# State space stage: step sizes ahead of the convolutions, logs spread ahead of the gate products

## The chip, the cores and the metric

The kernel runs on all 8 cores of one Trainium2 chip. The batch of 32 images is split, 4 images to a core, and every core runs the same program on its own images with the same weights; nothing is exchanged between cores. The metric is the device time in microseconds of the slowest core.

## The reference, cut to what matters

The whole is a vision tower of four layers, each an attention-like block and a feed-forward block with a residual around each. The change touches one block only, the state space block of the third layer (`L2_attn`), for sequences of 37 tokens with 256 channels:

```
h = h + _L2_attn_ref(_layernorm(h, axis=-1), ...)

zxBCdt = x @ in_proj_w.T
z  = zxBCdt[..., :D_INNER]                          # 512
xc = zxBCdt[..., D_INNER:2 * D_INNER]               # 512
Bm = zxBCdt[..., 2 * D_INNER:2 * D_INNER + N_HEADS] # 8 step sizes
Cm, dtm = ...                                       # 64 and 64, the gates B and C
dt = jax.nn.softplus(Bm + dt_bias)
xc = jax.nn.silu(_depthwise_causal_conv(xc, conv_w, conv_b))   # 4 taps
a_bar = jnp.exp(dt * A[None, None, :])              # A = -exp(A_log)
# scan: h = a_bar * h + B x;  y = C h
y = y + xh * D_param[None, None, :, None]
y = y.reshape(B_sz, L, D_INNER) * jax.nn.silu(z)
return _rms_norm(y, norm_w) @ out_proj_w.T
```

The kernel does the scan over tokens as products: with the running sum L of the logs `dt * A`, y is a matrix W of each head times x, where W at a pair of tokens is the exponential of a difference of two L, masked to earlier tokens, times the product of the gates C and B (called G).

## The kernel before, in words

A core holds its 4 sequences of 37 tokens as 148 columns (`COLS`), or as 2 tiles (`TILES`) of 74 rows (`ROWS`). The program is a row of stages, one function each, written by hand for each engine: the order of the lines in an engine's block is the order of its queue, and semaphores (`then_inc`, `wait_ge`) tie the engines together. There is no planner. `keep_warm(n)` (lines 128 to 132) issues n products of a tile of zeros on TensorE; such fillers have no use but to keep TensorE busy, and each shows as two instructions.

The stage around the change is `state_space` (line 1220). In the kernel before its order is as follows.

TensorE normalises and turns its input, then projects (line 1285): the 8 step sizes into bank 6, four blocks of x into banks 0 to 3, the gates B and C into banks 4 and 5. Then it projects z for the first tile into bank 7 (`project_z(0)`, line 1297, products on line 1290). It waits for the logs, turns them (line 1300), and spreads them: for each tile and half of the heads, a mask (line 1307) and four products (line 1310) into one of banks 0 to 3, after all six copies of the projections (`kept`). Then come the gate products G (line 1315), z of the second tile, three fillers, the turning of x (line 1325), the y products (line 1333), and for each tile three fillers and the turning of y (line 1342). The output products (line 1348) and three fillers end the stage.

ScalarE makes the step sizes' softplus (bias on line 1369, Abs, Exp and Ln on lines 1371, 1374 and 1377; `soft` counts them), with the copies of the projections (line 1361) between and after them. Then, with the negated logs as bias, it takes eight exponentials of a tile (line 1385), copies G (line 1389), takes the other eight, loads another table (line 1390), and runs Silu on the four convolved blocks (line 1393) and on z (line 1396), with the copies of the turned x (line 1398) between.

VectorE convolves block after block (`convolve(k)`, lines 1414 and 1418, one and three instructions). Its queue before has convolutions 0 and 1, then the step sizes (lines 1432 and 1434), the scan that sums the logs (line 1437), the negated logs (line 1440), convolutions 2 and 3, the products W with G (line 1449), x with the skip weights (line 1452), and for each tile y plus the skip (line 1456) and times z (line 1460). The end is the norm and the residual (lines 1462 and 1467). GpSimd takes only the root of the norm (line 1474). SyncE issues the two loads `l3a` and `l3f` at the start of the stage, for later stages.

The next stage begins with a norm of its own, and on TensorE with 11 fillers.

Of the kernel before, what the change touches and what calls it, by code (L numbers as in the profile page):

```python
# [162 lines left out]
def tile_cols(t):  # L163
    return slice(t * ROWS, (t + 1) * ROWS)
# [1055 lines left out]
def state_space(nc, m, dram):  # L1220
# [4 lines left out]
    KI = DI // 128  # L1225
    TAPS = 4
    HALF = H // 2
    with m.scope() as ctx:
# [24 lines left out]
        S = {n: m.sem("l2a_" + n) for n in (  # L1253
            "zeroed", "rounded", "ones_set", "ones_cut", "exp_a", "dt_made", "dt_kept", "dt_step", "soft", "logs_ready", "logs_turned",
            "negL_kept", "made", "kept", "convolved", "x_ready", "z_made", "z_kept", "logs_spread", "e_made", "g_made",
            "g_kept", "w_made", "x_turned", "x_kept", "y_made", "skipped", "y_summed", "y_ready", "squared", "held", "rooted",
            "y_turned", "yT_kept", "out_done", "added")}
# [7 lines left out]
        jobs = [(wx, 128 * k, 128, xc[:, k, :]) for k in range(KI)] + [(wB, 0, NS, BT[:, :]), (wC, 0, NS, CT[:, :])]  # L1265
        G_tiles = lambda x: x.rearrange("p (t n) -> p t n", t=TILES)[:, :, :ROWS]

        def over_rows(h):

            return m.ident[:, h:h + 1].broadcast_to([128, ROWS])  # L1270

        with m.block() as block:
            @block.sync
            def _(sp):
                m.load(sp, "l3a")
                m.load(sp, "l3f")

            @block.tensor
            def _(pe):
                norm.tensor(pe)  # L1280
                m.wait_loaded(pe, "l2a", "rows16")

                def project(out, w, col, M):
                    for k in range(KD):
                        mm = nc.tensor.matmul(out, w[:, k, col:col + M], m.xT[:, k, :], start=(k == 0), stop=(k == KD - 1))
                    return mm

                def project_z(t):
                    for k in range(KD):
                        mm = nc.tensor.matmul(m.ps[:ROWS, Z_BANK[t], :], m.xT[:, k, tile_cols(t)], wz[:, k, :],  # L1290
                                              start=(k == 0), stop=(k == KD - 1))
                    mm.then_inc(S["z_made"], 1)

                project(m.ps[:H, DT_BANK, :COLS], wdt, 0, H).then_inc(S["dt_made"], 1)
                for j, (w, col, M, _) in enumerate(jobs):
                    project(m.ps[:M, j, :COLS], w, col, M).then_inc(S["made"], 1)
                project_z(0)
                pe.wait_ge(S["logs_ready"], 1)
                for t in range(TILES):
                    mm = nc.tensor.transpose(m.ps[:ROWS, LOGS_BANK, t * H:(t + 1) * H], logs[:H, tile_cols(t)], m.ident[:H, :H])  # L1300
                mm.then_inc(S["logs_turned"], 1)
                pe.wait_ge(S["rounded"], 2)
                pe.wait_ge(S["kept"], len(jobs))
                for t in range(TILES):
                    for half in range(2):
                        bank = 2 * t + half
                        nc.tensor.matmul(m.ps[:ROWS, bank, :HALF * ROWS], ident[:, :], causal[:, :],
                                         start=True, stop=False, skip_group_check=True)
                        for j in range(HALF):
                            mm = nc.tensor.matmul(m.ps[:ROWS, bank, j * ROWS:(j + 1) * ROWS], over_rows(HALF * half + j),  # L1310
                                                  logs[:, tile_cols(t)], start=False, stop=(j == HALF - 1),
                                                  skip_group_check=True)
                        mm.then_inc(S["logs_spread"], 1)
                for t in range(TILES):
                    mm = nc.tensor.matmul(G_tiles(m.ps[:ROWS, G_BANK, :])[:, t, :], BT[:, tile_cols(t)], CT[:, tile_cols(t)],
                                          start=True, stop=True)
                mm.then_inc(S["g_made"], 1)
                project_z(1)
                pe.wait_ge(S["negL_kept"], 1)
                m.keep_warm(3, LOGS_BANK)  # L1320
                pe.wait_ge(S["x_ready"], KI)
                pe.wait_ge(S["e_made"], H)
                for t in range(TILES):
                    for k in range(KI):
                        mm = nc.tensor.transpose(m.ps[:ROWS, x_bank(t), k * 128:(k + 1) * 128], xc[:, k, tile_cols(t)],
                                                 m.ident[:, :])
                    mm.then_inc(S["x_turned"], 1)
                pe.wait_ge(S["e_made"], TILES * H)
                for t in range(TILES):
                    pe.wait_ge(S["w_made"], 2 * t + 2)  # L1330
                    pe.wait_ge(S["x_kept"], t + 1)
                    for h in range(H):
                        mm = nc.tensor.matmul(m.ps[:ROWS, y_bank(t), h * 64:(h + 1) * 64], W[:, t, h, :],
                                              x_tok[:, t, h * 64:(h + 1) * 64], start=True, stop=True)
                    mm.then_inc(S["y_made"], 1)
                pe.wait_ge(S["g_kept"], 1)
                pe.wait_ge(S["z_kept"], TILES)
                for t in range(TILES):
                    m.keep_warm(3, LOGS_BANK)
                    pe.wait_ge(S["y_ready"], t + 1)  # L1340
                    for k in range(KI):
                        mm = nc.tensor.transpose(m.ps[:, yT_bank(t), k * ROWS:(k + 1) * ROWS], y[:, t, k * 128:(k + 1) * 128],
                                                 m.ident[:ROWS, :ROWS])
                    mm.then_inc(S["y_turned"], 1)
                for t in range(TILES):
                    pe.wait_ge(S["yT_kept"], t + 1)
                    for k in range(KI):
                        mm = nc.tensor.matmul(m.ps[:ROWS, OUT_BANK[t], :D], yT[:, t, k, :], wo[:, k, :],
                                              start=(k == 0), stop=(k == KI - 1))
                    mm.then_inc(S["out_done"], 1)  # L1350
                m.keep_warm(3, 0)

            @block.scalar
            def _(act):
# [3 lines left out]
                def keep_job(j):  # L1358
                    _, _, M, dst = jobs[j]
                    act.wait_ge(S["made"], j + 1)  # L1360
                    nc.scalar.activation(dst, m.ps[:M, j, :COLS], ACT.Copy).then_inc(S["kept"], 1)
# [45 lines left out]
            def _(dve):  # L1407
                norm.vector(dve)
                def seqs(x, k):
                    return x[:, k, :].rearrange("p (s t) -> p s t", t=T)  # L1410

                def convolve(k):
                    dve.wait_ge(S["kept"], k + 1)
                    nc.vector.tensor_scalar(conv[:, k, :], xc[:, k, :], conv_w[:, k, 3:4], conv_b[:, k:k + 1], ALU.mult,
                                            ALU.add).then_inc(S["convolved"], 1)
                    for shift in range(1, TAPS):
                        dve.wait_ge(S["convolved"], TAPS * k + shift)
                        nc.vector.scalar_tensor_tensor(seqs(conv, k)[:, :, shift:], seqs(xc, k)[:, :, :T - shift],
                                                       conv_w[:, k, 3 - shift:4 - shift], seqs(conv, k)[:, :, shift:],
                                                       ALU.mult, ALU.add).then_inc(S["convolved"], 1)  # L1420
# [3 lines left out]
                dve.wait_ge(S["ones_set"], 1)  # L1424

                nc.vector.memset(ones[:, 0:COLS:T], 0.0).then_inc(S["ones_cut"], 1)
                convolve(0)
                convolve(1)
                dve.wait_ge(S["soft"], 3)
                dve.wait_ge(S["exp_a"], 1)  # L1430
                dve.wait_ge(S["ones_cut"], 1)
# [4 lines left out]
                dve.wait_ge(S["zeroed"], 2)  # L1436
                nc.vector.tensor_tensor_scan(logs[:H, :], ones[:, :], dt[:, :], 0.0, ALU.mult,
                                             ALU.add).then_inc(S["logs_ready"], 1)
                dve.wait_ge(S["logs_turned"], 1)
                nc.vector.tensor_scalar(negL[:, :, :], m.ps[:ROWS, LOGS_BANK, :TILES * H].rearrange("p (t h) -> p t h", h=H),  # L1440
                                        -1.0, None, ALU.mult).then_inc(S["negL_kept"], 1)
                convolve(2)
                convolve(3)
                dve.wait_ge(S["g_kept"], 1)
# [1199 lines left out]
```

## Time and profile before

| what | us |
| --- | --- |
| median of 3 runs (lowest to highest) | 483.73 (483.56 to 484.07) |
| profiled execution, its own time | 484.86 |
| span of its slowest core, core 6 | 483.1 |
| spans of its eight cores | 477.3 to 483.1 |
| TensorE products busy on core 6 | 444.3 (92%) |
| VectorE, ScalarE, GpSimd busy on core 6 | 209.8, 188.4, 48.4 |

The span runs from the first to the last instruction of a core; the time of an execution has 1.76 us around it. Positions in the rows below are microseconds from the start of the core's span. PE is TensorE's products, PEld its weight loads, DVE VectorE, ACT ScalarE, POOL GpSimd and SP SyncE. PEclk is the granted clock of TensorE as a share of 2.4 GHz, and 0.50 is its other level, 1.2 GHz. L1437 is line 1437 of the kernel.

### The profile page before, as it was taken

How to read it: one execution, taken by the hardware profiler on the slowest of the kernel's cores; microseconds unless marked ns; L12 is line 12 of the kernel's file. 1: busy time of each engine (PE TensorE's matmuls, PEld its weight loads, DVE VectorE, ACT ScalarE, POOL GpSimd, SP SyncE). 2: the span in 40 equal slices, each digit the busy share in tenths (PEclk: the TensorE clock that was granted, in tenths of full speed). 3: DMA queues.
4: the chain of work that ended last, by engine and by line, in shares of the span. 5: the costliest groups of instructions: out<-in, count | busy, mean ns of one | idle time of the engine just before them, and what ended most of it. 6: DMA issues, size and time to landing. Idle time of an engine off the chain costs nothing. (4 is left out here: it accounts for less than half of the span.)

```text
span 483.1 us, 8570 instructions; the slowest of 8 cores (477.3 to 483.1 us)
## 1 busy us (share of the span) xinstructions
PE 444.3 (92%) x3374; PEld 401.2 (83%) x3374; DVE 209.8 (43%) x524; ACT 188.4 (39%) x429; POOL 48.4 (10%) x52
## 2 busy tenths in 40 slices
PE   7897989988989999999888879799999999999995
PEld 5655858975868889999877866789999999999995
DVE  1393553546454466324149654544333333233321
ACT  3103031126244243435153202685554645545440
POOL 1081000100040031000005310200000000000000
PEclk8999999899799899999999999799999999999999
DMA  7991098065000005867850000000040413400000
GB/s 215 304 330 46 17 304 294 1 192 184 0 1 1 1 1 180 282 236 245 256 197 1 1 0 1 0 1 1 1 175 1 175 39 138 171 5 1 2 1 13
DMA packets 7231, 48.53 MB, mean 100 GB/s; under 512 B 852, under 2 KB 1384, under 8 KB 1800
## 3 DMA queue, kind: packets, MB, share of 16 engines
q1 hardware_dynamic: 6996, 47.75, 29.6%
q8 instruction: 27, 0.44, 0.4%
q10 hardware_dynamic: 196, 0.24, 0.2%
q14 instruction: 12, 0.10, 0.1%
HBM read 47.83 MB, written 0.15 MB: 99 GB/s over the span
## 5 line engine op out<-in xcount | busy, mean ns | idle before, releaser
L2393 ACT ACTIVATE l3f_hid<-ps,l3f_mean_scale 128x512 f32<-128x512 f32 x64 | 44.3, 692 | 54.2 <-PE ps L2309 54.2
L2319 PE MATMUL ps<-l3f_combT,l3f_hid 128*128 128x37 f32 x512 | 61.4, 278 | 0.0
L2319 PEld LDWEIGHTS ps<-l3f_combT,l3f_hid 128*128 128x128 f32 x512 | 59.8, 192 | 0.0
L132 PE MATMUL ps<-warm 128*128 128x128 f32 x368 | 51.6, 291 | 5.7 <-PEq L93 3.2
L132 PEld LDWEIGHTS ps<-warm 128*128 128x128 f32 x368 | 47.9, 204 | 8.2 <-issue 5.6
L2419 DVE SCALAR_TENSOR_TENSOR l3f_upT<-ps,pack_l3f,l3f_upT 128x148 fp32r<-128x148 f32 x64 | 20.8, 367 | 64.3 <-ACT l3f_upT L2384 64.3
L2285 PE MATMUL ps<-xT,ring 128*128 128x148 f32 x256 | 39.7, 300 | 0.8 <-DVE l3f_upT L2419 0.8
L2329 PE MATMUL ps<-l3f_backT,ring 128*128 128x148 f32 x256 | 38.5, 295 | 0.7 <-DVE l3f_backT L2428 0.7
L2297 PEld LDWEIGHTS ps<-l3f_ident,l3f_upT 128*111 128x111 f32 x256 | 34.9, 177 | 4.4 <-DVE l3f_upT L2419 0.6
L1607 PE MATMUL ps<-xT,ring 128*128 128x148 f32 x256 | 35.4, 299 | 0.9 <-ACT l2m_share L1680 0.9
L2384 ACT ACTIVATE l3f_upT<-ps,pack_l3f 128x296 fp32r<-128x296 f32 x64 | 29.3, 513 | 16.7 <-PE ps L2285 16.7
L2285 PEld LDWEIGHTS ps<-xT,ring 128*128 128x128 f32 x256 | 34.6, 194 | 1.0 <-DVE l3f_upT L2419 1.0
L1607 PEld LDWEIGHTS ps<-xT,ring 128*128 128x128 f32 x256 | 34.3, 198 | 1.1 <-ACT l2m_share L1680 1.1
L2329 PEld LDWEIGHTS ps<-l3f_backT,ring 128*128 128x128 f32 x256 | 33.9, 190 | 0.8 <-issue 0.7
L2297 PE MATMUL ps<-l3f_ident,l3f_upT 128*111 128x128 f32 x256 | 33.3, 252 | 0.5 <-DVE l3f_upT L2419 0.5
L1648 PE MATMUL ps<-l2m_hid,ring 128*128 128x148 f32 x256 | 33.5, 289 | 0.0
L1648 PEld LDWEIGHTS ps<-l2m_hid,ring 128*128 128x128 f32 x256 | 32.6, 190 | 0.2 <-issue 0.2
L1709 DVE TENSOR_TENSOR l2m_hid<-l2m_act_out,l2m_share 128x148 f32<-128x148 f32 x56 | 19.8, 362 | 29.5 <-ACT l2m_act_out L1686 29.2
L2309 PE MATMUL ps<-l3f_up,l3f_to_slots 111*128 111x512 f32 x64 | 31.3, 489 | 0.0
L2370 DVE CAST l3f_up<-ps 111x512 fp32r<-111x512 f32 x32 | 22.0, 686 | 18.2 <-PE ps L2297 18.1
L1686 ACT ACTIVATE l2m_act_out<-ps,pack_l2f 128x148 f32<-128x148 f32 x56 | 20.8, 384 | 16.0 <-PE ps L1607 7.3
L2428 DVE COPY l3f_backT<-ps 128x296 f32<-128x296 f32 x32 | 15.0, 467 | 23.3 <-PE ps L2319 23.3
(443 smaller groups left out, 642.0 us busy)
## 6 DMA issues: line engine op xcount, KB each, us to landing
ring<-in_experts_dram SPq DMA_DIRECT2D x36, 1024.0 KB, 8.8
pack_l2a<-in_pack_l2a_dram SPq DMA_DIRECT2D x1, 1684.0 KB, 21.3
pack_l<-in_pack_l_dram SPq DMA_DIRECT2D x1, 1662.0 KB, 16.4
pack_l3a<-in_pack_l3a_dram SPq DMA_DIRECT2D x1, 1299.0 KB, 11.9
pack_l2f<-in_pack_l2f_dram SPq DMA_DIRECT2D x1, 1072.0 KB, 23.0
pack_l3f<-in_pack_l3f_dram SPq DMA_DIRECT2D x1, 1058.0 KB, 14.1
pack_l0a<-in_pack_l0a_dram SPq DMA_DIRECT2D x1, 1025.0 KB, 10.9
ring<-in_tok_w_dram SPq DMA_DIRECT2D x2, 384.0 KB, 7.3
```

What stands on the lines that cost most here:

```text
L132: self.nc.tensor.matmul(self.ps[:, bank, :128], self.warm[:, :], self.warm[:, :], start=True, stop=True)
L1607: mm = self.nc.tensor.matmul(self.raised_in(c), self.w1(e)[:, k, f * 128:(f + 1) * 128], self.m.xT[:, k, :], start=(k == 0), stop=(k == KD ...
L1648: mm = nc.tensor.matmul(back.sums[:, d, :], self.w2(e)[:, f, d * 128:(d + 1) * 128], hid[:, e % 2, f, :], start=False, stop=(e == E - 1 an ...
L1686: nc.scalar.activation(act_out[:, c % 4, :], self.raised_in(c), ACT.Gelu_apprx_tanh, bias=b1[:, e, f:f + 1]).then_inc(S["gelued"], 1)
L2285: mm = nc.tensor.matmul(raised_token(e, f), w1(e)[:, k, f * 128:(f + 1) * 128], m.xT[:, k, :], start=(k == 0), stop=(k == KD - 1))
L2297: mm = nc.tensor.matmul(m.ps[:STACK, 2 + half, q * 128:(q + 1) * 128], upT[:, e % 2, half * KH + q, s, :, :].rearrange("p c t -> p (c t)") ...
L2309: nc.tensor.matmul(m.ps[:, half, :], to_slots[:STACK, e, s, :], up[:, n % 2, half * HALF:(half + 1) * HALF], start=True, stop=True).then_i ...
L2319: mm = nc.tensor.matmul(m.ps[:, 6, f * T:(f + 1) * T], hid[:, n % 2, f * 128:(f + 1) * 128], combT[:, e, s * T:(s + 1) * T], start=True, s ...
L2329: mm = nc.tensor.matmul(back.sums[:, d, :], w2(e)[:, f, d * 128:(d + 1) * 128], backT[:, e % 2, f, :], start=False, stop=(e == E - 1 and f ...
L2370: copy(up[:, n % 2, half * HALF:(half + 1) * HALF], m.ps[:STACK, 2 + half, :]).then_inc(up_kept[half], 1)
L2384: nc.scalar.activation(upT[:, e % 2, f, :, 0:PARTS:2, :], src, ACT.Identity, bias=b1[:, e, f:f + 1]).then_inc(S["high"], 1)
L2393: nc.scalar.activation(hid[:, n % 2, half * HALF:(half + 1) * HALF], m.ps[:, half, :], ACT.Gelu, scale=mean_scale[:, e, s:s + 1]).then_inc ...
```

## The change

In TensorE's queue the z projection of the first tile goes from ahead of the logs to behind the gate products, next to that of the second tile. The spreading of the logs waits for four copies (`KI`) of the projections, not for all six; the wait for all six stands ahead of the gate products. The three fillers ahead of the first turning of y are dropped, those ahead of the second stay. In VectorE's queue the step sizes and the scan come first, convolution 0 stands between the scan and the negated logs, and convolutions 1, 2 and 3 follow these.

```diff
--- before.py
+++ after.py
@@ -1294,13 +1294,12 @@
                 project(m.ps[:H, DT_BANK, :COLS], wdt, 0, H).then_inc(S["dt_made"], 1)
                 for j, (w, col, M, _) in enumerate(jobs):
                     project(m.ps[:M, j, :COLS], w, col, M).then_inc(S["made"], 1)
-                project_z(0)
                 pe.wait_ge(S["logs_ready"], 1)
                 for t in range(TILES):
                     mm = nc.tensor.transpose(m.ps[:ROWS, LOGS_BANK, t * H:(t + 1) * H], logs[:H, tile_cols(t)], m.ident[:H, :H])
                 mm.then_inc(S["logs_turned"], 1)
                 pe.wait_ge(S["rounded"], 2)
-                pe.wait_ge(S["kept"], len(jobs))
+                pe.wait_ge(S["kept"], KI)
                 for t in range(TILES):
                     for half in range(2):
                         bank = 2 * t + half
@@ -1311,10 +1310,12 @@
                                                   logs[:, tile_cols(t)], start=False, stop=(j == HALF - 1),
                                                   skip_group_check=True)
                         mm.then_inc(S["logs_spread"], 1)
+                pe.wait_ge(S["kept"], len(jobs))
                 for t in range(TILES):
                     mm = nc.tensor.matmul(G_tiles(m.ps[:ROWS, G_BANK, :])[:, t, :], BT[:, tile_cols(t)], CT[:, tile_cols(t)],
                                           start=True, stop=True)
                 mm.then_inc(S["g_made"], 1)
+                project_z(0)
                 project_z(1)
                 pe.wait_ge(S["negL_kept"], 1)
                 m.keep_warm(3, LOGS_BANK)
@@ -1336,7 +1337,8 @@
                 pe.wait_ge(S["g_kept"], 1)
                 pe.wait_ge(S["z_kept"], TILES)
                 for t in range(TILES):
-                    m.keep_warm(3, LOGS_BANK)
+                    if t == 1:
+                        m.keep_warm(3, LOGS_BANK)
                     pe.wait_ge(S["y_ready"], t + 1)
                     for k in range(KI):
                         mm = nc.tensor.transpose(m.ps[:, yT_bank(t), k * ROWS:(k + 1) * ROWS], y[:, t, k * 128:(k + 1) * 128],
@@ -1424,8 +1426,6 @@
                 dve.wait_ge(S["ones_set"], 1)
 
                 nc.vector.memset(ones[:, 0:COLS:T], 0.0).then_inc(S["ones_cut"], 1)
-                convolve(0)
-                convolve(1)
                 dve.wait_ge(S["soft"], 3)
                 dve.wait_ge(S["exp_a"], 1)
                 dve.wait_ge(S["ones_cut"], 1)
@@ -1436,9 +1436,11 @@
                 dve.wait_ge(S["zeroed"], 2)
                 nc.vector.tensor_tensor_scan(logs[:H, :], ones[:, :], dt[:, :], 0.0, ALU.mult,
                                              ALU.add).then_inc(S["logs_ready"], 1)
+                convolve(0)
                 dve.wait_ge(S["logs_turned"], 1)
                 nc.vector.tensor_scalar(negL[:, :, :], m.ps[:ROWS, LOGS_BANK, :TILES * H].rearrange("p (t h) -> p t h", h=H),
                                         -1.0, None, ALU.mult).then_inc(S["negL_kept"], 1)
+                convolve(1)
                 convolve(2)
                 convolve(3)
                 dve.wait_ge(S["g_kept"], 1)
```

## Rows read from the trace of the kernel before

**Rows 1.** Cores: span, mean granted TensorE clock.

```profile
core 0: 477.6 us, clock 0.986
...
core 4: 477.6 us, clock 0.981
...
core 6: 483.1 us, clock 0.972
```

**Rows 2.** Timeline core 6, to logs: start, length, engine, line, operation, tiles, count [idle].

```profile
107.56 0.31 ACT L1377 ACTIVATE l2a_mag<-l2a_mag 8x148 f32<-8x148 f32 x1
...
109.05 1.16 DVE L1418 SCALAR_TENSOR_TENSOR l2a_conv<-l2a_xc,pack_l2a,l2a_conv 128x144 f32<-128x144 f32 x3
...
110.14 0.29 DVE L1432 SCALAR_TENSOR_TENSOR l2a_dt<-l2a_dt,l2a_mag 8x148 f32<-8x148 f32 x1
...
110.78 0.46 DVE L1437 TENSOR_TENSOR_SCAN l2a_logs<-l2a_ones,l2a_dt 8x148 f32<-8x148 f32 x1
```

**Rows 3.** Timeline core 6, TensorE from z projection to turning of x.

```profile
109.42 1.94 PE L1290 MATMUL ps<-pack_l2a,xT 128*74 128x512 f32 x4
...
111.29 0.23 PE L1300 MATMUL ps<-ident,l2a_logs 8*74 8x8 f32 x2
...
114.70 1.94 PE L1290 MATMUL ps<-pack_l2a,xT 128*74 128x512 f32 x4
...
116.48 0.83 PE L132 MATMUL ps<-warm 128*128 128x128 f32 x6
...
119.12 1.07 PE L1325 MATMUL ps<-ident,l2a_xc 128*74 128x128 f32 x8 [1.81 <-ACT l2a_xc L1393]
```

**Rows 4.** Timeline core 6, VectorE and ScalarE from a convolution to Silu.

```profile
111.66 0.34 DVE L1414 TENSOR_SCALAR l2a_conv<-l2a_xc,pack_l2a 128x148 f32<-128x148 f32 x1
...
112.04 1.17 DVE L1418 SCALAR_TENSOR_TENSOR l2a_conv<-l2a_xc,pack_l2a,l2a_conv 128x144 f32<-128x144 f32 x3
...
112.46 1.79 ACT L1385 ACTIVATE l2a_W<-ps,l2a_negL 74x74 f32<-74x74 f32 x8 [2.65 <-PE ps L1310]
...
114.81 0.29 ACT L1389 ACTIVATE l2a_G<-ps 74x148 f32<-74x148 f32 x1 [0.56 <-PE ps L1315]
...
118.09 0.97 ACT L1393 ACTIVATE l2a_xc<-l2a_conv 128x148 f32<-128x148 f32 x4
```

**Rows 5.** Timeline core 6, TensorE: y products, filler, turning of y, next stage.

```profile
120.52 3.59 PE L1333 MATMUL ps<-l2a_x_tok,l2a_W 74*74 74x64 f32 x32 [0.34 <-ACT l2a_x_tok L1398]
...
123.90 1.60 PE L132 MATMUL ps<-warm 128*128 128x128 f32 x6
...
125.29 0.70 PE L1342 MATMUL ps<-ident,l2a_y 74*128 74x74 f32 x4
...
132.59 2.69 PE L132 MATMUL ps<-warm 128*128 128x128 f32 x22 [0.42 <-PEq L144]
```

**Rows 6.** Timeline core 0, TensorE from turning of x to next stage.

```profile
116.50 1.07 PE L1325 MATMUL ps<-ident,l2a_xc 128*74 128x128 f32 x8 [1.80 <-ACT l2a_xc L1393]
...
117.91 2.32 PE L1333 MATMUL ps<-l2a_x_tok,l2a_W 74*74 74x64 f32 x32 [0.34 <-ACT l2a_x_tok L1398]
...
120.83 0.48 PE L1342 MATMUL ps<-ident,l2a_y 74*128 74x74 f32 x4
...
127.17 2.69 PE L132 MATMUL ps<-warm 128*128 128x128 f32 x22 [0.42 <-PEq L144]
```

**Rows 7.** Timeline core 4, TensorE: start of the next stage.

```profile
130.07 2.69 PE L132 MATMUL ps<-warm 128*128 128x128 f32 x22 [0.42 <-PEq L144]
```

**Rows 8.** Windows core 6: stretch, length, busy by engine, PEclk, DMA share, GB/s.

```profile
121.00:128.00 7.00, 7.00 (x49) 6.91 (x48) 3.53 (x6) 1.48 (x5) 0.00 (x0) 0.52 0.00 0
160.00:172.00 12.00, 10.90 (x82) 10.32 (x81) 4.74 (x25) 4.47 (x11) 0.69 (x1) 0.86 0.00 1
```

**Rows 9.** Windows core 0, from Silu to next stage.

```profile
114.00:128.00 14.00, 11.31 (x96) 9.37 (x95) 6.37 (x14) 7.38 (x17) 0.69 (x1) 1.00 0.00 0
```

**Rows 10.** Windows core 4, the stretch matching core 6's later one.

```profile
157.00:170.00 13.00, 10.99 (x97) 10.14 (x96) 6.14 (x27) 5.30 (x13) 0.69 (x1) 1.00 0.00 1
```

## The prediction

> **What bounds the kernel now.** I read the view of the cores first, because the time is that of the slowest core. Core 6 sets it with 483.1 us, cores 0 and 4 take 477.6, and their mean granted clocks differ [rows 1]: the reader is to see that the same program loses a different amount of TensorE clock on each core. The edit lies in the state space stage, so next I read the timeline of that stage on core 6, engine by engine. TensorE is busy nearly all through it, but it has two holes with a cause. The step sizes depend on ScalarE's last logarithm, which ends at 107.87 (107.56 + 0.31), yet VectorE begins on them at 110.14, since two convolutions stand ahead in its queue; the scan that gives the logs ends at 111.24 and TensorE turns the logs at 111.29 [rows 2, 3]. The second hole is the 1.81 us ahead of the turning of x at 119.12, where TensorE has nothing left and waits for ScalarE's Silu [rows 3].
>
> Then I read the windows. On core 6 the granted clock is 0.52 on average from 121 to 128 us, so mostly the lower level, 1.2 GHz; it falls there after that hole and the shorter one of 0.34 ahead of the y products [rows 5, 8]. Core 0 has the same two holes (1.80 and 0.34) and keeps 1.00, the level of 2.4 GHz [rows 6, 9]. From the first turning of x to the first filler of the next stage core 6 takes 132.59 - 119.12 = 13.47, core 0 takes 127.17 - 116.50 = 10.67 [rows 3, 5, 6]. The price of the fallen clock in this stage is thus 2.80 us, measured on the same instructions.
>
> **Does time saved here reach the end?** From the next stage's first filler to the end of the span core 6 takes 483.1 - 132.59 = 350.5 and core 0, which arrives 5.4 us earlier, 477.6 - 127.17 = 350.4 [rows 1, 5, 6]. Nothing later waits for a fixed moment. Core 4 takes only 477.6 - 130.07 = 347.5 [rows 1, 7], so the rest can differ by 3.0 us. Part of that is a later stretch: core 6 has 0.86 from 160 to 172, core 4 keeps 1.00 in the matching stretch [rows 8, 10]. That is 0.14 x 12.00 = 1.7 us.
>
> **The change part by part.** *Step sizes first.* The three VectorE instructions take from 110.14 to 111.24, 1.10 us. Begun at 107.87 they end at 108.97, and 0.05 later TensorE could take the logs. But TensorE is still projecting: it comes free where it began the z projection, at 109.42. So the logs are turned at 109.42 instead of 111.29, 1.87 us earlier, now set by TensorE itself, with 0.4 us to spare on VectorE.
>
> *The first convolution between the scan and the negated logs.* One convolution is 0.34 + 1.17 = 1.51 us [rows 4]. It holds the negated logs, queued behind it, until about 110.5 to 110.7, and ScalarE's exponentials wait for them. TensorE's first spread block would let the exponentials begin 1.17 after the turning, as before (112.46 - 111.29), so at 110.59. The added wait is 0 to 0.15 us. It costs nothing: the eight exponentials take 1.79 and end by 112.5, then ScalarE waits anyway for the gate products, which come 1.87 earlier, at 114.81 - 1.87 = 112.94. That slack of 0.4 is the cover.
>
> *The other convolutions* follow from about 110.7 and end 3 x 1.51 later, at 115.3. Silu, which needs them, begins at 118.09 - 1.87 = 116.2. Cover 0.9 us, cost nothing. The products with the gates, queued on VectorE behind the convolutions, began about when the old order released them, and are needed only at the y products.
>
> *Logs spread ahead of the gate products, with the smaller wait.* The spread blocks need only the four x banks. All six copies were done long before the logs in the old order, and the copies precede the new start too, or come before the gate products; nothing, bound 0 to 0.1.
>
> *The first z projection moved behind the gate products.* It now takes the place that the second one had, at 114.70 - 1.87 = 112.83; the second follows 1.78 later (116.48 - 114.70) at 114.61, the filler at 116.39, ending at 117.2. The x to be turned is ready at 119.12 - 1.87 = 117.25. So the moved work fills the hole of 1.81 exactly and delays nothing; if it were late, the cost is bounded by a part of the 0.83 filler, 0 to 0.5. I take 0. ScalarE reads z only after Silu. No DMA is moved, and neither SP's nor POOL's queue is passed.
>
> *The clock.* With the hole filled TensorE runs without a break from the projections to the turning of x. Left are the 0.34 ahead of the y products and, with the first filler gone, the wait for y. What this does to the clock no row shows directly. Bounds: 0 (it falls as before) and 2.80 (it stays, as on core 0). I take 2.80, as core 0 kept its clock with the whole hole still there, and the changed stretch is denser than core 0's everywhere but at the dropped filler.
> By the Trainium skill, page "TensorE: Matmul & The Clock Gate", section "Part 4: PE-mode transpose", transposes do not count as TensorE activity in the way products do, which would make the turning of x and y part of the idle time and speak for the bound of 0. Core 0, which turned x between two holes and kept the clock, does not bear it out [rows 6, 9].
>
> *The dropped filler.* At the full clock it hides a wait: on core 0 the y products end at 117.91 + 2.32 = 120.23 and the turning of y starts at 120.83, when y is there [rows 6]; dropping it gains 0. At the lower clock it is in the way: on core 6 the y products end at 120.52 + 3.59 = 124.11, the filler of 1.60 follows, and y is turned at 125.29 [rows 5]; dropping it gains 1.18. The two cases exclude each other.
>
> **Sum:** 1.87 + 2.80 + 0 = 4.67 us off the slowest core. The profiled execution took 484.86 (483.1 span and 1.76 around it), 1.13 above the median of 483.73; off the profiled one that leaves 480.2, off the median 479.1.
>
> **The rivals.**
> *The clock falls all the same* on the slowest core. Against it: the filled hole, core 0. For it: core 6 lost the clock after 2.15 us of holes in all, and the new order keeps small transposes and adds a wait. The gain is then 1.87, and up to 1.18 more from the filler: 480.7 to 481.9. Chance 0.21. The rule of the Trainium skill named above would lead to this case.
> *The later half-clock stretches shift.* Which core meets them depends on when it arrives, as core 4 against core 6 shows. One fewer on the slowest core gives 479.1 - 1.7 = 477.4, two fewer (3.0) 476.1, one more 480.8. Chances 0.19, 0.07 and 0.06.
> *The dropped filler loses the clock (slower).* Place: the wait between the y products and the first turning of y, 0.60 on core 0, which TensorE now spends idle. If the clock falls there and stays low past the output products, what ran at full clock doubles: the output products, the two turnings and the remaining fillers, most of the 127.17 - 120.83 = 6.34 us that core 0 takes from there to the next stage. Price up to 6.3, against 4.67 gained: 485.4. It decides once more than 4.67 us of full-clock work runs at half; the stretch on core 6 cost 2.80, so this needs far more than was seen. Chance 0.03.
> *The change does nothing*: the logs come no earlier (a later input than the logarithm), or the time is absorbed. Against: the queue order on VectorE and the equal rest of cores 0 and 6. 483.7, chance 0.04.
>
> **How the numbers follow.** The sum with the rest of the kernel as it was has 0.40, the largest single case: 479.1. The range takes in one fewer later stretch and half of two fewer, and at the top the fallen clock without gain from the filler: 476.6 to 481.9. About 0.2% (1 us) is what a measurement of this kernel can tell from no change. Faster 0.40 + 0.21 + 0.19 + 0.07 + 0.06 = 0.93, same 0.04, slower 0.03.
>
> **What would show it.** Right: the scan directly after the logarithm; the logs turned within 0.1 us of the end of the last projection; two z projections back to back and under 0.3 us of idle time ahead of the turning of x; a granted clock of 1.00 through the y products, which take 2.3 instead of 3.6; 10.7 us from the turning of x to the next stage. Wrong: exponentials that start later than 1.5 us after the logs are turned; a Silu waiting for the last convolution; an idle TensorE ahead of the turning of y followed by 1.2 GHz; or a stage that is shorter by 4.7 with a rest that is longer.

## The result, and the profile after

The changed kernel takes 480.06 us in the median of 7 runs (478.79 to 481.99), the kernel before 483.73 (483.56 to 484.26). The ratio is 0.9925, 95% interval 0.9904 to 0.9947: faster by 0.5 to 1.0%. The profiled execution took 478.93. Some executions behind the experiments below were disturbed on two or four cores from about 288 us on; of those only the state space stage is compared, which is over by 133 us.

Two cores of the profile after, in the view of cores:

```profile
core 1: 473.7 us, clock 0.982
...
core 6: 477.1 us, clock 0.977
```

Core 6 is the slowest again, 6.0 us shorter than in [rows 1]. That is not all the change's: it comes to the stage's first projection (line 1285) at 101.86, and no edited line has run by then. The profile of before has that row 3.59 later on core 6:

```profile
105.45 4.03 PE L1285 MATMUL ps<-xT,pack_l2a 128*8 128x148 f32 x28 [0.41 <-DVE xT L356]
```

So I measure the stage by two lengths that do not depend on the arrival. **A** is from the first projection to the turning of x, **B** from there to the next stage's first filler. Before, A is 119.12 - 105.45 = 13.67 on core 6, and B is 13.47 there and 10.67 on core 0 [rows 3, 5, 6].

The timeline of core 6 after, VectorE and ScalarE from the logarithm to Silu (start, length, engine, line, operation, tiles, count, idle time ahead):

```profile
103.96 0.31 ACT L1379 ACTIVATE l2a_mag<-l2a_mag 8x148 f32<-8x148 f32 x1
...
104.30 0.30 DVE L1432 SCALAR_TENSOR_TENSOR l2a_dt<-l2a_dt,l2a_mag 8x148 f32<-8x148 f32 x1 [2.23 <-ACT l2a_mag L1379]
...
104.95 0.45 DVE L1437 TENSOR_TENSOR_SCAN l2a_logs<-l2a_ones,l2a_dt 8x148 f32<-8x148 f32 x1
...
106.98 1.78 ACT L1387 ACTIVATE l2a_W<-ps,l2a_negL 74x74 f32<-74x74 f32 x8 [0.77 <-DVE l2a_negL L1441]
...
109.33 0.29 ACT L1391 ACTIVATE l2a_G<-ps 74x148 f32<-74x148 f32 x1 [0.57 <-PE ps L1315]
...
110.17 1.17 DVE L1420 SCALAR_TENSOR_TENSOR l2a_conv<-l2a_xc,pack_l2a,l2a_conv 128x144 f32<-128x144 f32 x3
...
112.61 0.97 ACT L1395 ACTIVATE l2a_xc<-l2a_conv 128x148 f32<-128x148 f32 x4
```

The step sizes begin at 104.30, 0.03 after the logarithm ends; the scan ends at 105.40. In [rows 2] two convolutions stood between. ScalarE still waits for the gate products between its two groups of exponentials (109.33 - 106.98 - 1.78 = 0.57), as in [rows 4]. The last convolution, the row at 110.17, ends at 111.34, more than a microsecond ahead of Silu at 112.61.

TensorE on the same core, from the first projection to the next stage:

```profile
101.86 4.03 PE L1285 MATMUL ps<-xT,pack_l2a 128*8 128x148 f32 x28 [0.41 <-DVE xT L356]
...
105.82 0.24 PE L1299 MATMUL ps<-ident,l2a_logs 8*74 8x8 f32 x2
...
109.22 3.66 PE L1290 MATMUL ps<-pack_l2a,xT 128*74 128x512 f32 x8
...
113.64 1.07 PE L1326 MATMUL ps<-ident,l2a_xc 128*74 128x128 f32 x8
...
115.05 2.32 PE L1334 MATMUL ps<-l2a_x_tok,l2a_W 74*74 74x64 f32 x32 [0.34 <-ACT l2a_x_tok L1400]
...
118.06 0.73 PE L1344 MATMUL ps<-ident,l2a_y 74*128 74x74 f32 x4 [0.70 <-DVE l2a_y L1462]
...
125.65 2.69 PE L132 MATMUL ps<-warm 128*128 128x128 f32 x22 [0.42 <-PEq L144]
```

The logs are turned 3.96 after the first projection, directly behind the last one; before it was 111.29 - 105.45 = 5.84 [rows 3]. The two z projections are one block of eight instructions from 109.22, and no idle time stands ahead of the turning of x, where [rows 3] have 1.81. A is 113.64 - 101.86 = 11.78, B is 125.65 - 113.64 = 12.01.

On core 1 the same stretch is shorter:

```profile
112.86 1.07 PE L1326 MATMUL ps<-ident,l2a_xc 128*74 128x128 f32 x8
114.27 2.32 PE L1334 MATMUL ps<-l2a_x_tok,l2a_W 74*74 74x64 f32 x32 [0.34 <-ACT l2a_x_tok L1400]
117.28 0.45 PE L1344 MATMUL ps<-ident,l2a_y 74*128 74x74 f32 x4 [0.70 <-DVE l2a_y L1462]
...
123.53 2.69 PE L132 MATMUL ps<-warm 128*128 128x128 f32 x22 [0.42 <-PEq L144]
```

B is 123.53 - 112.86 = 10.67 there. The clock makes the difference. Windows of core 6 (stretch, length, busy time of PE, PEld, DVE, ACT, POOL, then PEclk, DMA share, GB/s):

```profile
110.00:118.00 8.00, 6.93 (x53) 4.57 (x51) 5.50 (x13) 5.59 (x16) 0.00 (x0) 1.00 0.19 76
118.00:122.00 4.00, 3.94 (x19) 3.43 (x20) 1.37 (x3) 2.04 (x6) 0.01 (x1) 0.57 0.00 0
```

and of core 1:

```profile
109.00:124.00 15.00, 13.38 (x94) 9.46 (x93) 8.50 (x20) 8.38 (x24) 0.69 (x1) 1.00 0.08 28
```

Core 1 keeps 2.4 GHz throughout. Core 6 keeps it through the y products, which take 2.32 as on core 1, and falls to 1.2 GHz where TensorE has waited 0.70 for y, the wait that the dropped fillers used to cover. Six of the eight cores read like core 1, cores 6 and 7 like core 6.

### The profile page after: what moved, and what is told of

It reads as the page before. It is cut to its first block and busy times, and to the rows that moved or that the text cites. A ratio compares the mean times of both kernels' runs of the same rounds, so it can differ in the third digit from the quotient of the medians.

```text
span 477.1 us, 8558 instructions; the slowest of 8 cores (473.4 to 477.1 us)
## 1 busy us (share of the span) xinstructions
PE 440.4 (92%) x3368; PEld 396.9 (83%) x3368; DVE 209.2 (44%) x524; ACT 187.8 (39%) x429; POOL 48.3 (10%) x52
## 5 line engine op out<-in xcount | busy, mean ns | idle before, releaser
L132 PE MATMUL ps<-warm 128*128 128x128 f32 x362 | 50.1, 289 | 5.7 <-PEq L93 3.2
L132 PEld LDWEIGHTS ps<-warm 128*128 128x128 f32 x362 | 46.6, 202 | 8.2 <-issue 5.6
```

The source lines that it names most:

```text
L132: self.nc.tensor.matmul(self.ps[:, bank, :128], self.warm[:, :], self.warm[:, :], start=True, stop=True)
```

## The experiments

A and B on all eight cores of each profile, worked out from the timelines as above:

| kernel | A, us | B, us (number of cores) |
| --- | --- | --- |
| before | 13.66 to 13.67 | 13.45 to 13.48 (7), 10.67 (1) |
| changed, three profiles | 11.78 to 11.80 | 10.66 to 10.70 (20), 12.01 to 12.04 (4) |
| before, hole filled with fillers | 13.66 to 13.68 | 10.67 to 10.68 (8) |
| before, z move alone | 13.66 to 13.67 (4), 15.26 (2), 16.62 (2) | 10.63 to 10.68 (8) |
| before, VectorE's order alone | 13.65 to 13.67 | 13.47 to 13.50 (8) |
| before, first fillers dropped alone | 13.66 to 13.68 | 10.67 to 10.69 (3), 12.76 to 12.78 (4), 13.58 (1) |
| changed, first fillers back, two profiles | 11.78 to 11.80 | 10.66 to 10.70 (16) |
| changed, both groups dropped | 11.77 to 11.80 | 10.67 (3), 12.35 to 12.36 (3), 13.26 (1), 13.41 (1) |
| changed, two small parts undone | 12.12 to 12.15 | 10.66 to 10.70 (8) |

My theory: the gain has two terms, an earlier turning of the logs (A) and a clock that no longer falls (B), and the dropped fillers put a part of the second at risk. The rivals are named run by run, and a ratio to the kernel before wherever a run has one.

**The clock by itself: the hole filled with fillers, no step moved.**

```diff
                 pe.wait_ge(S["negL_kept"], 1)
-                m.keep_warm(3, LOGS_BANK)
+                m.keep_warm(10, LOGS_BANK)
```

> The kernel before, its order untouched, with ten fillers in place of three ahead of the turning of x, so that the hole of 1.81 us there shrinks to about 0.2. The price of the clock by itself. Theory 1: A stays 13.7, B falls from 13.5 to 10.7 on seven of eight cores; time 480.9, ratio 0.994, with no step of the calculation moved. Rival (the clock stayed up because the new order brings y sooner after the projections, not because the hole is filled): B stays 13.5 on most cores, ratio 1.000.

Measured: ratio 0.9913 (0.9877 to 0.9949). TensorE on core 1 and its window over the stage:

```profile
115.82 2.39 PE L132 MATMUL ps<-warm 128*128 128x128 f32 x20
118.47 1.07 PE L1325 MATMUL ps<-ident,l2a_xc 128*74 128x128 f32 x8 [0.26 <-ACT l2a_xc L1393]
...
129.15 1.13 PE L132 MATMUL ps<-warm 128*128 128x128 f32 x8 [0.42 <-PEq L144]
```

```profile
104.00:130.00 26.00, 24.45 (x192) 19.00 (x190) 14.88 (x40) 14.74 (x47) 0.69 (x1) 1.00 0.40 131
```

Twenty filler instructions stand where six did [rows 3], the idle time ahead of the turning of x is 0.26, and the clock stays at 1.00; B is 129.15 - 118.47 = 10.68 by these rows, on all eight cores about the same. A is as before. So the 2.80 us are the clock's, the idle time ahead of the turning of x is what cost them, and the new order is not needed for them. The rival falls.

**The z projection moved alone.**

```diff
-                project_z(0)
                 pe.wait_ge(S["logs_ready"], 1)
...
                 mm.then_inc(S["g_made"], 1)
+                project_z(0)
                 project_z(1)
```

> The kernel before with only the first z projection moved behind the gate products; VectorE's order and the fillers as before. TensorE then has its hole of 1.8 us ahead of the logs and none ahead of the turning of x. A stays 13.7, since the logs come no earlier. Theory 1 (the place of the hole decides: behind it must follow dense products): B is 10.7 on all or nearly all cores, so the stage is 2.8 shorter than before on them, time 480.9, ratio 0.994. Rival (the amount of idle time in the stage decides): B stays 13.5 on most cores, ratio 1.000.

Measured: ratio 0.9901 (0.9862 to 0.9940). B is as expected on all eight cores. A is a miss: it stays 13.7 on only four. On core 5 it is 118.01 - 101.39 = 16.62:

```profile
101.39 4.03 PE L1285 MATMUL ps<-xT,pack_l2a 128*8 128x148 f32 x28 [0.41 <-DVE xT L356]
107.22 0.23 PE L1299 MATMUL ps<-ident,l2a_logs 8*74 8x8 f32 x2 [1.81 <-DVE l2a_logs L1437]
...
118.01 1.04 PE L1325 MATMUL ps<-ident,l2a_xc 128*74 128x128 f32 x8
...
128.65 2.58 PE L132 MATMUL ps<-warm 128*128 128x128 f32 x21 [0.42 <-PEq L144]
```

```profile
109.00:116.00 7.00, 7.00 (x27) 4.10 (x27) 3.26 (x9) 4.94 (x19) 0.00 (x0) 0.52 0.04 12
```

The hole of 1.81 has gone from the turning of x to the turning of the logs, and there the clock fell too on four cores, to an average of 0.52 here, which lengthens the spread blocks and the z projections. So "dense products behind the hole keep the clock" was wrong: the same hole costs the clock on some cores in both places. It takes VectorE's new order, or fillers, to close it.

**VectorE's order alone.**

```diff
-                convolve(0)
-                convolve(1)
                 dve.wait_ge(S["soft"], 3)
...
+                convolve(0)
                 dve.wait_ge(S["logs_turned"], 1)
...
+                convolve(1)
                 convolve(2)
```

> The kernel before with only VectorE's queue changed: step sizes and scan first, convolution 0 between the scan and the negated logs. TensorE's order and fillers as before. My theory: the logs are ready 1.9 us earlier, but TensorE is then inside the first z projection and turns them when that ends, so A falls by 0.1 to 0.2 only (13.5), the hole ahead of the turning of x stays, and B is 13.5 on most cores: ratio 1.000. Rival (VectorE's order alone was what held the stage): A falls by 1.9 to 11.8.

Measured: A 13.65 to 13.67, B 13.47 to 13.50 on all cores, so no gain at all, not even the 0.1. The scan on VectorE, then TensorE, on core 6:

```profile
107.84 0.46 DVE L1435 TENSOR_TENSOR_SCAN l2a_logs<-l2a_ones,l2a_dt 8x148 f32<-8x148 f32 x1
```

```profile
108.70 1.94 PE L1290 MATMUL ps<-pack_l2a,xT 128*74 128x512 f32 x4
110.57 0.24 PE L1300 MATMUL ps<-ident,l2a_logs 8*74 8x8 f32 x2
...
118.41 1.07 PE L1325 MATMUL ps<-ident,l2a_xc 128*74 128x128 f32 x8 [1.81 <-ACT l2a_xc L1393]
```

The logs are summed at 108.30, but TensorE goes into the z projection at 108.70 and turns them at 110.57. The hole of 1.81 is still there. The two moves gain the 1.88 of A only together: one makes the logs early, the other makes TensorE free for them.

**The first fillers dropped from the kernel before.**

```diff
-                    m.keep_warm(3, LOGS_BANK)
+                    if t == 1:
+                        m.keep_warm(3, LOGS_BANK)
```

> The kernel before without the three fillers ahead of the first turning of y, nothing else. By the prediction's step for the lower clock: on cores whose clock has fallen B is 13.47 - 1.18 = 12.3, as the filler stood in the way there; on a core that keeps its clock B stays 10.7. Rival (the low stretch only shifts onto the output products and the gain is lost there): B is 13.0 to 13.5 on the fallen cores. A is 13.7.

Measured: of the five cores whose clock falls, four fall behind the hole as before, with B 12.76 to 12.78, so the filler was worth 0.70 there and not 1.18. Core 5 is one of them:

```profile
123.75 0.70 PE L1343 MATMUL ps<-ident,l2a_y 74*128 74x74 f32 x4
...
126.12 4.29 PE L1349 MATMUL ps<-pack_l2a,l2a_yT 128*74 128x256 f32 x16
```

The filler is gone ahead of the turning of y at 123.75, but the output products take 4.29 against 3.86 on core 6 of the kernel before: more of them run at 1.2 GHz. The rival is half right. Core 4 falls elsewhere:

```profile
118.05 2.32 PE L1333 MATMUL ps<-l2a_x_tok,l2a_W 74*74 74x64 f32 x32 [0.34 <-ACT l2a_x_tok L1399]
121.06 0.73 PE L1343 MATMUL ps<-ident,l2a_y 74*128 74x74 f32 x4 [0.70 <-DVE l2a_y L1461]
...
123.45 5.70 PE L1349 MATMUL ps<-pack_l2a,l2a_yT 128*74 128x256 f32 x16
```

Its y products run at the full clock, then TensorE waits 0.70 with no filler, and the turning of y, the fillers and the output products (5.70, against 4.29 on core 5) are slow: B is 13.58, no better than before. The three cores that keep their clock have 10.67 to 10.69, as core 0 has with the fillers, so at the full clock the filler was worth nothing.

**The first fillers put back into the changed kernel, twice.**

```diff
-                    if t == 1:
-                        m.keep_warm(3, LOGS_BANK)
+                    m.keep_warm(3, LOGS_BANK)
```

> The changed kernel with the three fillers ahead of the first turning of y put back. Theory 1 (the dropped filler lets the clock fall on some cores): B is 10.7 on all eight cores, nowhere 12.0, and the time is 0 to 1.3 us below the changed kernel's on the same chip. Rival (the turning of x, the y products and the wait ahead of them are light enough by themselves): two or so of the eight cores still show 12 or more for B, and the time is that of the changed kernel. A stays 11.8 in both.

> The changed kernel with the first group of fillers put back, a second time, as a candidate for the better version. Theory 1: B is 10.7 on all eight cores again, and the time is 0 to 1.3 us below the changed kernel's in the same rounds. Rival: one or more cores fall here too, and the two kernels cannot be told apart in anything.

Measured: B 10.66 to 10.70 on all sixteen cores. On core 6 of the first of the two:

```profile
113.75 2.32 PE L1334 MATMUL ps<-l2a_x_tok,l2a_W 74*74 74x64 f32 x32 [0.34 <-ACT l2a_x_tok L1399]
115.90 0.89 PE L132 MATMUL ps<-warm 128*128 128x128 f32 x6
116.67 0.47 PE L1343 MATMUL ps<-ident,l2a_y 74*128 74x74 f32 x4
```

The fillers start at 115.90 and y is turned at 116.67, which is 2.92 after the y products began, as on core 0 in [rows 6] (120.83 - 117.91): at the full clock they delay nothing. The first run gave a ratio of 0.9867 (0.9825 to 0.9909) beside 0.9850 (0.9814 to 0.9887) for the changed kernel in the same rounds; the second gave no usable ratio. The time does not tell the two kernels apart, as the intervals overlap, so the 0 to 1.3 us less that I expected is not shown. The stage does, on the cores that fall.

**The changed kernel again, twice.**

> The changed kernel once more, beside three variants on the same chip. A is the time from the first projection to the turning of x (before: 13.67 on core 6; after: 11.78), B the time from the turning of x to the next stage's first filler (before: 13.47 on core 6, 10.67 on core 0; after: 10.67 on six cores, 12.0 on cores 6 and 7). My theory: A is 11.8 on all cores, since no clock takes part in it; B is 10.7 on most cores and 12.0 on a few, as the clock falls at the wait for y only on cores that arrive there at an unlucky moment; ratio to the kernel before about 0.992. Rival: the two cores with 12.0 were an accident of one execution; then B is 10.7 on all eight. A clock of 0.81 in later stretches, seen on all eight cores of the first profile of the changed kernel: if it belongs to the change it is here again, if it belongs to the chip or the moment it is here and in the variants alike, or in none.

> The changed kernel a third time, for the share of cores on which the clock falls at the wait for y. So far B (from the turning of x to the next stage) was 12.0 on two of sixteen cores and 10.7 on the others. Theory 1: some of these eight show 12.0 or more again, none to three; ratio to before 0.985 to 0.993.

Measured: ratios 0.9850 (0.9814 to 0.9887), where about 0.992 was expected, and 0.9935 (0.9901 to 0.9969), where 0.985 to 0.993 was. None of eight cores fell in the stage in the first, as its rival had it; two of eight fell in the second (B 12.03 and 12.04), so the rival does not hold. In all, 4 of 24 against 0 of 16 with the fillers back. These counts alone are thin: behind the same hole of 1.81 seven, eight and four of eight cores fell (the kernel before, VectorE's order alone, the first fillers dropped alone). Counted over all profiles, of the cores that come through the y products at the full clock, 7 of 44 fall where the first wait for y has no fillers (4 of 24 here, 1 of 4 with the fillers dropped alone, 2 of 8 and 0 of 8 in the two runs below), and none of 33 where it has them. Each of the seven falls at that wait, which is what supports the theory. What picks these cores no run shows.

**Both groups of fillers dropped.**

> The changed kernel without the second group of three fillers too, so that TensorE idles at both waits for y. If missing fillers at the waits for y let the clock fall (theory 1), more cores fall here than the two of sixteen seen in the changed kernel: B is 11.5 or more on at least three of eight. If the fillers do not matter for the clock (rival), B is 10.7 or a little less on all eight. A is 11.8.

```diff
-                    if t == 1:
-                        m.keep_warm(3, LOGS_BANK)
                     pe.wait_ge(S["y_ready"], t + 1)
```

Measured: five of eight cores fall, 12.35 to 13.41. Two of them, cores 1 and 7, fall at the first wait, as in the changed kernel. On core 7 TensorE waits 0.70 and 0.51 for the two halves of y, and then the 16 output products take 6.12:

```profile
116.42 0.73 PE L1342 MATMUL ps<-ident,l2a_y 74*128 74x74 f32 x4 [0.70 <-DVE l2a_y L1460]
117.66 0.75 PE L1342 MATMUL ps<-ident,l2a_y 74*128 74x74 f32 x4 [0.51 <-DVE l2a_y L1460]
118.20 6.12 PE L1348 MATMUL ps<-pack_l2a,l2a_yT 128*74 128x256 f32 x16
```

Cores 3, 5 and 6 turn both halves at the full clock and fall behind the second wait, which the changed kernel still covers. On core 3:

```profile
118.50 0.48 PE L1342 MATMUL ps<-ident,l2a_y 74*128 74x74 f32 x4 [0.78 <-DVE l2a_y L1460]
118.81 5.30 PE L1348 MATMUL ps<-pack_l2a,l2a_yT 128*74 128x256 f32 x16
```

On core 0, whose clock stays, the same output products take 3.62. The rival, that fillers at these waits do not matter, falls.

**Two small parts undone.**

```diff
-                pe.wait_ge(S["kept"], KI)
+                pe.wait_ge(S["kept"], len(jobs))
...
-                convolve(0)
                 dve.wait_ge(S["logs_turned"], 1)
...
+                convolve(0)
                 convolve(1)
```

> The changed kernel with two small parts undone: the spread blocks wait for all six copies again, and convolution 0 stands behind the negated logs, with 1, 2 and 3. My theory: both are covered. The exponentials start 0.1 to 0.2 us sooner after the logs, nothing else moves; A stays 11.8 and B 10.7 on most cores, time that of the changed kernel. Rival (they carry some of the gain): A is above 12.0.

Measured: A is 12.12 to 12.15, 0.34 more than the changed kernel, so my expectation missed and the rival holds. Three rows of core 6 in order of time tell which part it is:

```profile
105.03 0.24 PE L1299 MATMUL ps<-ident,l2a_logs 8*74 8x8 f32 x2
105.13 0.29 ACT L1363 ACTIVATE l2a_CT<-ps 64x148 f32<-64x148 f32 x1 [0.22 <-PE ps L1285]
...
105.56 0.33 PE L1306 MATMUL ps<-l2a_causal,l2a_ident 74*74 74x296 f32 x1 [0.30 <-ACT l2a_CT L1363]
```

The logs are turned at 105.03, but the mask of the first spread block waits 0.30 for ScalarE's copy of the gate C, which ends at 105.42. It is the smaller wait that carries the 0.3; the place of convolution 0 is covered: with it undone the exponentials wait for the spread block, and in the changed kernel they start 1.16 after the turning of the logs, against 1.17 in the kernel before.

## Why the prediction was right, and where a step was off

The direction and the range held: 480.06 against a forecast of 479.1, inside 476.6 to 481.9. Not every step did. By its steps:

- *Step sizes first, 1.87.* A fell by 1.87 to 1.88 (from 13.66 or 13.67 to 11.78 to 11.80) on every core, and the logs are turned directly behind the last projection. The single moves gain nothing in A, so the term belongs to the pair, and 0.34 of it comes only with the smaller wait.
- *Convolution 0 ahead of the negated logs, the other convolutions, z behind the gate products: nothing.* Right. The exponentials start 106.98 - 105.82 = 1.16 after the turning of the logs, and no idle time stands ahead of the turning of x.
- *The smaller wait: nothing, bound 0 to 0.1.* Off. The copies do not all precede the new start; with the old wait A would have been 0.34 longer. The sum was not touched: it moved the spread blocks together with the logs, which the smaller wait allows.
- *The clock, 2.80.* Right on 20 of 24 cores (B 10.66 to 10.70), and the run with the hole filled shows that the idle time is the cause. The reason given for it was weaker than the result: core 0, which kept its clock with the hole still there, is the only one of eight that did, and the other seven had the same two holes. Core 0 showed the price, not that the clock would stay. By the Trainium skill, page "TensorE: Matmul & The Clock Gate", section "Part 4: PE-mode transpose", the turning of x should not have counted as activity in the way products do; the clock held through it on every core of every run in which the hole ahead of it was closed. Whether it adds to the falls at the wait for y, no run here shows.
- *The dropped filler: nothing at the full clock.* This step failed. It saw the idle time that the filler covered (0.60 forecast, 0.70 measured) as free; the rival that placed the loss of the clock there had a chance of 0.03 and a price of up to 6.3. The loss happened on 4 of 24 cores, at 12.01 - 10.67 = 1.34 on core 6, too little to make the kernel slower. It is one of the prediction's own signs of being wrong: an idle TensorE ahead of the turning of y, followed by 1.2 GHz. On a core with the fallen clock the term was off too, 0.70 for 1.18.
- *The size, 4.67.* The medians differ by 3.67. Against a core whose clock fell before, the stage is (13.67 + 13.47) - (11.79 + 10.67) = 4.68 shorter on 20 cores and 3.35 on the four. The slowest core of the profile, core 6, is one of the four, and its rest behind the stage took 350.5 before and 477.1 - 125.65 = 351.4 after, so 0.9 went there in this execution. There the clock is low in two stretches in which core 6 of the kernel before has 1.00: one of 0.82 (291 to 298, in the last section), and this one, shown after and before:

```profile
312.00:318.00 6.00, 6.00 (x37) 5.82 (x36) 2.01 (x6) 3.94 (x8) 0.00 (x0) 0.72 0.01 3
```

```profile
319.00:325.00 6.00, 6.00 (x51) 5.77 (x50) 2.59 (x6) 5.00 (x11) 0.00 (x0) 1.00 0.01 3
```

That the later stretches shift was one of the rivals. Of the other six runs there is no trace. In five of them the slowest core stands 1.0 to 3.5 above the next one and has the lowest granted clock of the eight, so it met more slow stretches than the others; whether the stage holds one of them, or only the rest, stays open. Nor is the miss of 1.0 us clear of the scatter: the forecast is a ratio of 0.9903, and the changed kernel gave 0.9925, 0.9850 and 0.9935 in three measurements, the first two with intervals that do not overlap. The prediction's 1 us for what a measurement can tell was too small.

## What to carry to other kernels

When a queue order holds back a result, look at what the engine that needs it is doing then: VectorE's move and TensorE's move brought x to its turning no earlier by themselves, and 1.88 us earlier together, 0.34 of it through the smaller wait. Idle time on TensorE of 1.8 us was worth more through the clock (2.80) than through its own length, so independent work belongs there, and fillers do where there is none. A filler that hides a wait cost nothing here at the full clock; dropping it saved nothing and lost the clock on some cores.

## What was not expected of the hardware

A third level of the granted clock: in the first profile of the changed kernel all eight cores show 0.81 for some microseconds about 290 us into the run. Core 6 there, and core 2 in the second profile of the same kernel in the matching stretch:

```profile
291.00:298.00 7.00, 5.22 (x24) 2.83 (x23) 4.25 (x5) 3.49 (x8) 0.47 (x1) 0.82 0.00 0
```

```profile
290.00:298.00 8.00, 5.95 (x29) 2.99 (x27) 4.84 (x5) 4.08 (x10) 1.38 (x3) 1.00 0.00 0
```

The second has 1.00 throughout. The kernel before with its first fillers dropped has the level too, so the new order is not needed for it. Cores 0 and 2 of that run, both of die 0:

```profile
292.00:296.00 4.00, 3.23 (x19) 2.03 (x17) 2.39 (x3) 1.13 (x3) 0.00 (x0) 0.81 0.00 0
```

```profile
292.00:296.00 4.00, 4.00 (x11) 1.40 (x10) 2.11 (x3) 1.38 (x3) 0.90 (x2) 1.00 0.01 4
```

By the Trainium skill, page "TensorE: Matmul & The Clock Gate", section "Part 1: The HAM clock gate", a limit on peak current takes a whole die to 13/16, 0.81, once three of its cores run dense products. The value agrees; the whole die does not, as cores 0 and 1 have 0.81 here while cores 2 and 3 keep 1.00. The cause no run here shows.

Short idle times were enough to lose the clock: 0.34 and 0.70 us with 2.32 us of small products between them, on 4 of 24 cores.
